# Second feed-forward layer moved into the attention of the following batch, with one softmax division in five moved to ScalarE

## The diff under test

The second feed-forward layer of batch b - 1 is computed in the slots of batch b, by new functions `finish` on TensorE, ScalarE and VectorE and `norm_last` on GpSimd, at places given by a table `FIN`. It uses the buffers of the first layer. `x_all` gets a block of zeros ahead of batch 0, so that the loop's first pass has something to work on, and the last batch is finished behind the attention. The output is stored in pairs of batches between the last iterations. ScalarE divides the steps n with n % 5 == 2 (two row tiles of 256 columns each), GpSimd the others; square of Relu is ScalarE's in this layer as it was in the first. The copy of the query latents into `nqb` is issued at the end of the third iteration of a batch, where it was issued in the fourth.

```diff
+def by_scalar(n):
+    return n % 5 == 2
+FIN = {28: ["c_xt"], 36: ["c_r"], 38: ["c_k"], 43: ["c_v"]}
 # _sequence
+            if 0 <= s < B * G * NS and it < ITERS:
+                for name in FIN.get(s % (G * NS) + CUT, []):
+                    seq.append((name, s // (G * NS)))
+    return seq + [(u, B) for u in FIN_UNITS]
 # sync
 def mid(now):
     ...
+                if now.made is not None and now.g == G - 2:
+                    load_nqb(now.made)
 def head(now):
     ...
-                if new:
-                    load_nqb(now.made)
     ...
             for g in range(G - 1):
                 mid(last_now(g))
+                store(2 * g)
+                store(2 * g + 1)
                 head(after(last_now(g)))
-            with sp.Fori(0, B) as b:
     ...
 # tensor
+            def finish(now, name):
+                c = now.fin
+                if name == "c_xt":
+                    pe.wait_ge(F["xn"], c + 1)
+                    turned(now, name, m_xn)
+                elif name == "c_r":
+                    pe.wait_ge(F["mix"], 2 * c + 1)
+                    by_tiles(now, name, m_xr, wr_s[:])
+                elif name == "c_k":
+                    pe.wait_ge(F["mix"], 2 * c + 2)
+                    features(now, name, wk_s[:], m_xk[:])
+                elif name == "c_v":
+                    pe.wait_ge(F["ka"], c + 1)
+                    by_tiles(now, name, m_kr, wv_s[:])
 def transpose_step(now, n):
-                pe.wait_ge(s_norm, it * NS + n + 1)
+                pe.wait_ge(s_norm[by_scalar(n)], it * NORMS[by_scalar(n)] + normalised_by(n))
     ...
-            with pe.Fori(0, B // 2) as i:
-                ffn(pair_of(i))
+            for name in FIN_UNITS:
+                finish(END, name)
 # scalar
+            def normalise_step(now, n):
+                act.wait_ge(s_linv, now.it * NS + n + 1)
+                p, i = n % NS % P_RING * T, 2 * (n % NS)
+                for j, (a, h, qt, at, w) in enumerate(parts(n % NS)):
+                    cols = probs[:, p + at:p + at + w]
+                    m = act.activation(cols, cols, ACT.Copy, scale=linv[:, i + j:i + j + 1])
+                m.then_inc(s_norm[True], 1)
+            def finish(now, s):
+                c = now.fin
+                if s == 28:
+                    take(now, "c_xt", m_xt[:, 1:T + 1], F["xt"])
+                if s == 30:
+                    act.wait_ge(F["xt"], c + 1)
+                    act.activation(m_xr[:], m_xt[:, 0:T], ACT.Copy, scale=om[:, 0:1]).then_inc(F["prev"], 1)
+                    act.activation(m_xk[:], m_xt[:, 0:T], ACT.Copy, scale=om[:, 1:2]).then_inc(F["prev"], 1)
+                if s == 36:
+                    act.wait_ge(*unit_done(now, "c_r"))
     ...
+                    act.activation(m_sig[:], bank_of(now, "c_r")[:], ACT.Tanh, scale=0.5).then_inc(F["sig"], 1)
+                if s == 38:
+                    act.wait_ge(*unit_done(now, "c_k"))
+                    act.activation(m_kr[:], bank_of(now, "c_k")[:], ACT.Relu).then_inc(F["kr"], 1)
+                    act.wait_ge(F["kr"], c + 1)
+                    act.activation(m_kr[:], m_kr[:], ACT.Square).then_inc(F["ka"], 1)
 def slots(now, some):
     ...
                     exp_step(now, n)
+                    if (n or not now.first) and by_scalar(n - 1):
+                        normalise_step(now, n - 1)
 # gpsimd
 def slots(now, some):
-                    if n or not now.first:
+                    if (n or not now.first) and not by_scalar(n - 1):
                         normalise_step(now, n - 1)
     ...
+                    if now.fin is not None and now.s0 + n == 20:
+                        norm_last(now.fin)
 # vector
+            def finish(now, s):
+                c = now.fin
+                xb = x_all[:, bass.ds(c * T, T)]
+                if s == 19:
+                    dve.wait_ge(s_x2, 1 + G * c)
+                    moments(c, xb, m_xin, m_stats, m_mv, m_var, S0)
+                    variance(c, m_stats, m_mv, m_var, S0)
+                if s == 25:
+                    normalise(c, m_xin, m_xn, m_mv, m_rstd, S0)
+                if s in (32, 33):
     ...
+                if s == 44:
+                    dve.wait_ge(F["sig"], c + 1)
+                    dve.wait_ge(*unit_done(now, "c_v"))
     ...
```

More of the change, by code:

```diff
@@ L69, in moved_by, with normalised_by @@
     return n // 2 + 1
+def by_scalar(n):
+    return n % 5 == 2
+NORMS = {True: NS // 5, False: NS - NS // 5}
+def normalised_by(n):
+    pairs = (n + 3) // 5
+    return pairs if by_scalar(n) else n + 1 - pairs
 PAIR = 20 * 128
@@ L79 @@
 TOP_AT = (54, 55, 56, 58, 59, 62, 63, 64)
+FIN = {28: ["c_xt"], 36: ["c_r"], 38: ["c_k"], 43: ["c_v"]}
+FIN_UNITS = [u for s in sorted(FIN) for u in FIN[s]]
 BATCH_UNITS = [u for s in sorted(MADE) for u in MADE[s]]
@@ L96, in _sequence @@
                     seq.append((name, s // (G * NS) + 1))
-    return seq
+            if 0 <= s < B * G * NS and it < ITERS:
+                for name in FIN.get(s % (G * NS) + CUT, []):
+                    seq.append((name, s // (G * NS)))
+    return seq + [(u, B) for u in FIN_UNITS]
 SEQ = _sequence()
@@ L114 @@
     s0: int = 0
+    fin: object = None
+    fins: int = -1
     first: bool = False
@@ L148, in macaron_kernel @@
         heads = sb("heads", [128, 4 * HG * T + 10 * T])
-        arenas = {"even": probs_t, "odd": heads, "heads": heads}
+        arenas = {"heads": heads}
         used = {stage: 0 for stage in arenas}
@@ L156, in shared @@
             return arena[0:rows, used[stage] - width:used[stage]]
-        def twice(rows, width):
-            return [shared(rows, width, "even"), shared(rows, width, "odd")]
-        x_all = sb("x_all", [128, B * T])
+        x_all = sb("x_all", [128, (B + 1) * T])
         ident = sb("ident", [128, 128])
@@ L179, in macaron_kernel @@
         bank_free = sb("bank_free", [128, 1])
[L182 to L186, removed]
         m_xin, m_xn, m_xk, m_xr, m_kr, m_sig, m_xn2, m_xt2 = (
@@ L238, in macaron_kernel @@
             sem(n) for n in ("s_const", "s_late", "s_x0", "s_xin", "s_cvt", "s_masks", "s_power", "s_wlz"))
-        F = {n: sem(f"s_c_{n}") for n in ("xin", "stat", "mv", "mean", "var", "rstd", "xn", "xtp", "xt", "prev", "mix",
-                                          "r", "k", "kr", "ka", "v", "sig", "gated", "x")}
+        F = {n: sem(f"s_f_{n}") for n in ("xin", "stat", "mv", "mean", "var", "rstd", "xn", "xt", "prev", "mix", "kr",
+                                          "ka", "sig", "gated", "x")}
         M = {n: sem(f"s_m_{n}") for n in ("xin", "stat", "mv", "mean", "var", "rstd", "xn", "xt", "prev", "mix", "kr",
@@ L245, in macaron_kernel @@
                                           "rank", "code", "codel", "onehot", "selb")}
+        s_xz = sem("s_xz")
         s_zero, s_gb = sem("s_zero"), sem("s_gb")
@@ L259, in macaron_kernel @@
         s_ev = {True: sem("s_ev_vector"), False: sem("s_ev_scalar")}
-        s_o, s_linv, s_norm, s_acc, s_linv2, s_n2 = (
-            sem(n) for n in ("s_o", "s_linv", "s_norm", "s_acc", "s_linv2", "s_n2"))
+        s_o, s_linv, s_acc, s_linv2, s_n2 = (
+            sem(n) for n in ("s_o", "s_linv", "s_acc", "s_linv2", "s_n2"))
+        s_norm = {True: sem("s_norm_scalar"), False: sem("s_norm_pool")}
         s_x2 = sem("s_x2")
@@ L274, in macaron_kernel @@
                    "lat1": (M["latc"], 2, 2), "imp": (M["row"], 1, 1), "codes": (M["codel"], 1, 1),
+                   "c_xt": (F["xt"], 1, 1), "c_k": (F["kr"], 1, 1), "c_r": (F["sig"], 1, 1), "c_v": (F["gated"], 1, 1),
                    "tr_q": (M["nq"], 1, 1), "tr_k": (M["ck"], 1, 1), "gather": (M["selb"], 1, 1)}
@@ L280, in number @@
                 return now.made, now.mades
+            if name in FIN_UNITS:
+                return now.fin, now.fins
             return now.it + d, now.its + d
@@ L297, in macaron_kernel @@
         N_LATE = 16 * len(late)
[L298 to L302, removed]
         def loop_now(b, g):
-            return Now(G * b + g, g, g, b, b + 1, 1, NS * g)
+            return Now(G * b + g, g, g, b, b + 1, 1, NS * g, b, 0)
         def last_now(g):
             it = ITERS - G + g
-            return Now(it, it, g, B - 1, last=it == ITERS - 1)
+            return Now(it, it, g, B - 1, None, -1, NS * g, B - 1, B - 1, last=it == ITERS - 1)
         def after(now):
@@ L315, in after @@
             return Now(now.it + 1, now.its + 1, (now.g + 1) % G, now.batch + 1 if over else now.batch,
-                       now.made, now.mades, now.s0 + NS, last=now.made is None and now.its + 1 == ITERS - 1)
+                       now.made, now.mades, now.s0 + NS, now.fin, now.fins, last=now.made is None and now.its + 1 == ITERS - 1)
+        END = Now(ITERS, ITERS, 0, fin=B, fins=B)
         NOW0 = Now(0, 0, 0, 0, None, -1, first=True)
@@ L323, in load_x @@
             def load_x(b, done):
-                sp.dma_start(x_all[:, b * T:(b + 1) * T].rearrange("p (n c) -> p n c", n=NT),
```

(111 more changed lines are left out.)

## The program it belongs to

```python
# x: (8, 512, 128) float32
x = x + 0.5 * ffn(layernorm(x))      # 1: first feed-forward layer
x = x + attn(layernorm(x))           # 2: 16 heads, three attentions mixed by a gate
x = x + 0.5 * ffn(layernorm(x))      # 3: second feed-forward layer, same weights

def ffn(x):                          # C = 128
    x_prev = shift x by one token (zeros first)
    xr = mu_r * x + (1 - mu_r) * x_prev
    xk = mu_k * x + (1 - mu_k) * x_prev
    r = sigmoid(xr @ W_r.T)
    return r * (square(relu(xk @ W_k.T)) @ W_v.T)

def attn(x):
    # latents -> q (32 + 64 rotary), a causal attention on latent keys, one on the 32 tokens
    # with the highest score x @ w_imp, and a causal one on plain keys; softmax in each
    return (g0 * a1 + g1 * a2 + g2 * a3) @ w_proj
```

## Where the time went without the edit

| | us |
|---|---|
| median of 3 runs | 1671.16 |
| the profiled execution's own time | 1674.2 |
| its span in the trace | 1672.6 |
| TensorE busy | 1584.3 (95%) |
| GpSimd busy | 1328.0 (79%) |
| VectorE busy | 1231.6 (74%) |
| ScalarE busy | 966.4 (58%) |
| chain of waits: TensorE's share | 84% |

### One profiled run, no edit

The page is one execution under the profiler, slowest core; times in us unless marked ns, Lnnn a source line. Parts: engine busy times, 40 slices in busy tenths (PEclk is TensorE's granted clock), DMA queues, the critical chain, the costliest instruction groups (busy, mean ns, idle before and its releaser), DMA issues.

```text
span 1672.6 us, 34435 instructions
## 1 busy us (share of the span) xinstructions
PE 1584.3 (95%) x10016; PEld 1035.9 (62%) x10016; DVE 1231.6 (74%) x3425; ACT 966.4 (58%) x2921; POOL 1328.0 (79%) x1255
## 2 busy tenths in 40 slices
PE   3699999999999999999999999999999999999966
PEld 2366666666666666666666666666666666666644
DVE  3487786778767786787777787778866887667658
ACT  1165665666556665656656666566556655566634
POOL 1198887898878898888878898888888888888841
PEclk9599999999999999999999999999999999999978
DMA  2322222221321222122222222221222123222101
GB/s 60 105 54 64 54 75 74 59 53 47 88 65 50 58 74 76 45 53 64 79 58 62 62 52 73 65 64 50 75 71 58 47 56 93 60 57 61 35 1 50
DMA packets 96993, 102.27 MB, mean 61 GB/s; under 512 B 37408, under 2 KB 55072, under 8 KB 96800
## 3 DMA queue, kind: packets, MB, share of 16 engines
q1 hardware_dynamic: 96800, 99.88, 22.8%
HBM read 27.95 MB, written 2.10 MB: 18 GB/s over the span
## 4 chain that ended last, share of the span: by engine, by line
PE 84%; DVE 9%; issue 4%; ACT 1%; SPq 1%; POOL 1%; DMA 0%; DVEq 0%; ACTq 0%; POOLq 0%
PE bank L588 31%; PE bank L609 15%; PE bank L510 10%; PE bank L620 9%; PE bank L506 6%; PE bank L593 2%; PE bank L500 2%; PE bank L631 2%; PE bank L700 2%; DVE negmax L1237 1%; PE bank L642 1%; PE bank L596 1%; PE bank L536 1%; DVE probs_t L1251 1%; PE bank L569 1%
## 5 line engine op out<-in xcount | busy, mean ns | idle before, releaser
L973 POOL TENSOR_SCALAR probs<-probs,linv 128x256 f32<-128x256 f32 (+3 forms) x1024 | 1115.0, 1102 | 226.3 <-DVE linv L1260 220.6
L797 ACT ACTIVATE probs<-bank,negmax 128x256 f32<-128x256 f32 (+3 forms) x1024 | 534.5, 527 | 521.8 <-DVE negmax L1237 410.4
L588 PE MATMUL bank<-heads 96*128 96x128 f32 (+3 forms) x2048 | 670.7, 439 | 7.2 <-issue 7.1
L1237 DVE TENSOR_REDUCE negmax<-bank 128x1 f32<-128x128 f32 (+2 forms) x768 | 367.3, 506 | 197.9 <-PE bank L596 104.5
L588 PEld LDWEIGHTS bank<-heads 96*128 96x128 f32 x2048 | 320.0, 191 | 166.5 <-issue 139.8
L609 PEld LDWEIGHTS bank<-ident,probs 128*128 128x128 f32 x2560 | 290.4, 141 | 164.9 <-issue 127.4
L609 PE MATMUL bank<-ident,probs 128*128 128x128 f32 x2560 | 387.0, 274 | 4.0 <-ACT probs_t L812 1.7
L797 ACT ACTIVATION_READ_ACCUMULATOR probs<-bank,negmax 128x1 f32 x1024 | 203.6, 199 | 0.0
L1251 DVE COPY probs_t<-bank 128x512 f32<-128x512 f32 (+2 forms) x384 | 179.8, 496 | 2.2 <-PE bank L609 2.2
L812 ACT ACTIVATE probs_t<-bank 128x128 f32<-128x128 f32 (+2 forms) x384 | 159.6, 454 | 13.7 <-issue 9.9
L1232 DVE TENSOR_REDUCE negmax<-bank 128x2 f32<-128x512 f32 x128 | 87.9, 687 | 49.6 <-PE bank L593 46.0
(11 more groups left out here) (201 smaller groups left out, 1856.2 us busy)
## 6 DMA issues: line engine op xcount, KB each, us to landing
heads<-heads SPq DMA_DIRECT2D x768, 64.0 KB, 2.0
wcs_s<-in_wc SPq DMA_DIRECT2D x32, 256.0 KB, 3.3
wcw_s<-in_wc SPq DMA_DIRECT2D x32, 256.0 KB, 3.1
heads<-k_out SPq DMA_DIRECT2D x128, 64.0 KB, 2.0
ksh<-s_out SPq DMA_DIRECT2D x384, 4.0 KB, 1.7
wq_s<-in_wq SPq DMA_DIRECT2D x32, 144.0 KB, 2.4
heads<-m_ck SPq DMA_DIRECT2D x32, 128.0 KB, 2.1
x_all<-in_x SPq DMA_DIRECT2D x8, 256.0 KB, 4.0
```

Of the source, the lines that this page charges most:

```text
L588: pe.matmul(o[:, at:at + w], qh[:, h * T + qt * 128:h * T + w], (k1h, kwh)[a][:, h * T:h * T + w], start=(at == 0), stop=False)
L797: m = act.activation(probs[:, p + at:p + at + w], s_bank[S_BANK[n]][:, at:at + w], ACT.Exp, bias=negmax[:, r:r + 1], accum_out=lsum[:, i:i ...
L973: m = pool.tensor_scalar(cols, cols, linv[:, i + j:i + j + 1], None, ALU.mult)
L1237: m = dve.tensor_reduce(negmax[:, r:r + 1], src[:, at:at + w], axis=AX.X, op=ALU.max, negate=True)
```

## On the chip

Run time stayed within half a per cent, up by 0.24%.

The changed kernel took 1676.74 us (median of 18 runs, 1667.05 to 1681.11) beside 1671.7 us (median of 18 runs) for the kernel before: a ratio of 1.0024, 95% interval 1.0012 to 1.0035. By the ratio it is slower by about 4 us (the medians differ by 5), where 1659 us was predicted. The profiled execution took 1678.1 us, its span 1676.3 us.

What follows compares the result with a forecast made beforehand. The prediction took TensorE to bound the loop over batches. From 1671.2 us it took 40 for the shorter closing stage, added 25 for the moved layer and 3 for new waits: 1659 us, range 1651 to 1668.

Steps and rivals of the forecast that it cites:

- the moved layer was to gain 15 us: Feed-forward layer moved from the closing stage into the loop: 40 us removed after the attention, 25 us added in the loop.
- TensorE bounds the loop, so work put on it is paid in full: Loop over batches: TensorE busy 1411.9 of 1425 us; each moved feed-forward batch adds 3.1 us, eight times, +25 us.
- a wait that was named and came: Shared banks in the loop: query product one unit behind chosen scores VectorE must read; within the 3 us allowed for waits.
- The closing stage shrinks by 40 us: After the attention: one batch remains instead of eight in pairs; last add ends about 1628.5 us instead of 1668.6, -40 us.
- the forecast's steps: Closing stage, remaining batch: inverse root 1.1 us, normalise 1.3, transposes 1.1, and so on to gate and add 1.3.
- Relief of GpSimd buys next to nothing: Loop over batches: GpSimd is busy 1221 of 1425 us, but the chain is TensorE work, so relieving it gains almost nothing.
- The earlier copy of the query latents: Loop: issuing this copy earlier gives nothing, since the chain shows no wait for it.
- I allow 3 us of new TensorE waits: Loop: +3 us for fuller ScalarE slots from its divisions and shorter distance between users of the two shared banks.
- ScalarE had 557 us of idle time: Loop: ScalarE's 557 us idle set against 128 divided steps, some 91 us or more of added work.
- The rival named in the prediction: Loop: ScalarE's late exponentials hold TensorE 0.2 us on each of 128 steps, 26 us more, 1682 us; slower given 0.06.
- A chance of 0.06 for slower: Whole kernel: chances given were faster by over 0.2% 0.88, within 0.2% 0.06, slower 0.06.

## Review

### Why the prediction was wrong

**The main cause.** The kernel became 4 us slower because ScalarE divides step 7, and step 2, of the 20 score steps of each iteration by their row sums. With all divisions on GpSimd and the rest of the change kept, it took 1662.9 us where the kernel before took 1671.4 (ratio 0.9941); with the divisions alone moved it took 1688.4 (ratio 1.0100). With ScalarE dividing steps 12 and 17 only, which is half of its divisions, it took 1659.3 us; with step 7 alone 1677.0 us, with step 2 alone 1671.3 us (on another chip, where the kernel before took 1672.8). By the ratios step 7 alone costs about 14.6 us and step 2 alone 8.9, all four steps together about 14; why together less than the sum stays open. So the prediction had the moved layer right in the main and failed for the moved divisions. That 1659.3 is also the predicted number is partly luck: the moved layer was to gain 15 us, and without any division on ScalarE 8.5 were measured (9.9 by the ratio).

**TensorE bounds the loop, so work put on it is paid in full: right.** The moved layer was priced at 3.1 us for each of eight batches, 25 us. With all divisions on GpSimd, each iteration that holds it grew by 3.5 us, and the last one, over two iterations, by 3.75: 28.3 us. A little of that is a wait that was named and came: a query product now stands one unit behind the chosen scores in the shared banks and waits for VectorE, 0.2 us eight times, 1.5 us in all.

**The closing stage shrinks by 40 us: right.** From the last copy of the attention's sum to the end it fell from 63.3 to 21.0 us, by 42.3. The one batch that is left took 13.4 us from the inverse root to the last add, where the forecast's steps add up to 14.3.

**Relief of GpSimd buys next to nothing: right.** It was busy 223 us less, and between 100 and 1600 us TensorE's matrix work shows no wait for it, before or after. The earlier copy of the query latents was rightly given nothing; TensorE has no wait for it in either trace.

**The step that failed: "I allow 3 us of new TensorE waits", and the reason given for it, that ScalarE had 557 us of idle time.** The loop grew by 45.6 us, of which the moved layer is 28.3; the other 17 us stand where the prediction had 3. By the starts of the 32 copies of the attention's sum, in us:

| iterations | before | after | all divisions on GpSimd |
|---|---|---|---|
| seven with the moved layer's products | 324.6 | 349.2 | 349.2 |
| the seven that follow | 342.8 | 344.9 | 342.9 |
| the seven after those | 330.8 | 331.8 | 330.8 |
| six with the loop's branch | 304.2 | 319.3 | 309.0 |
| the last four | 174.1 | 176.9 | 175.8 |

Most of it lies in the six iterations that hold the loop's branch. They grew by 15.1 us: 4.8 us with all divisions on GpSimd too, of which these runs explain only a part (five of their six stretches around the branch ran at a mean clock of 0.86, four before), and 10.3 us only with ScalarE's divisions. Three things are in the 15.1 us. The pause at the branch: 15.6 us in total after, 11.0 before, 11.1 with all divisions on GpSimd. The wait for ScalarE's copy out of PSUM of `v1`, the values of the attention on latent keys, which stands behind the two divisions of step 2: 0.7 us, six times here (4.2 us) and once outside. And the granted clock behind the pause. The 12 us around each branch, from about 3 us before TensorE resumes to 9 behind, before (two of the six; the others are 0.86, 1.00, 0.86 and 0.86):

```profile
286.00:298.00 12.00, 9.97 (x50) 5.99 (x50) 9.82 (x32) 6.81 (x21) 8.05 (x7) 1.00 0.12 29
479.00:491.00 12.00, 9.95 (x43) 5.75 (x42) 8.88 (x30) 5.84 (x18) 7.01 (x7) 0.86 0.11 27
...
```

and after (columns: busy us of TensorE, its weight loads, VectorE, ScalarE, GpSimd, each with its instructions; granted clock; DMA share; GB/s):

```profile
291.00:303.00 12.00, 9.61 (x32) 5.85 (x31) 7.89 (x25) 5.19 (x18) 5.60 (x6) 0.72 0.12 29
491.80:503.80 12.00, 9.48 (x41) 5.57 (x40) 8.71 (x29) 6.11 (x18) 6.68 (x7) 0.86 0.12 29
691.10:703.10 12.00, 9.31 (x47) 5.79 (x46) 9.56 (x32) 7.19 (x22) 7.75 (x8) 1.00 0.13 31
889.00:901.00 12.00, 9.21 (x32) 5.42 (x30) 7.74 (x25) 5.18 (x16) 5.58 (x6) 0.72 0.12 29
1089.50:1101.50 12.00, 9.42 (x31) 5.72 (x30) 7.65 (x24) 4.92 (x15) 5.32 (x6) 0.72 0.12 29
1290.60:1302.60 12.00, 9.33 (x39) 5.35 (x38) 8.48 (x29) 5.89 (x18) 6.45 (x7) 0.86 0.12 29
```

Part of these stretches runs at the lower of TensorE's two levels (1.2 instead of 2.4 GHz), and more of it after: the mean is 0.81 against 0.91. As an estimate from these rows, 12 us times the missing share, summed, is 13.4 us after and 6.7 before; with 4.6 us of pauses and 4.2 of waits, these 6.7 us more come to 15.5 us, against the 15.1 measured. What it costs is in the durations of these iterations after: 51.3 us at a granted clock of 1.00, 52.6 and 52.8 at 0.86, 54.1, 54.1 and 54.4 at 0.72. A mean of 0.72 came three times in six behind pauses of 2.4 to 2.8 us in the changed kernel, three times in six with the divisions alone moved, twice with step 7 alone, never in the kernel before, with all divisions on GpSimd, or with steps 12 and 17; but once with step 2 alone, whose pauses are short. That a longer pause makes it likelier fits these counts; it is not shown by itself.

The mechanism of the longer pause is one that a count of idle time cannot show. That step 7's division makes it is shown by the runs; how, is a reading of the traces. ScalarE's two divisions (0.9 us) delay its copy of transposed values by 0.8 us. TensorE's matrix work does not wait for that copy, as it is still 0.7 us early. But TensorE's sequencer, which hands out instructions ahead of the engine, seems to: the fetch of the code behind the branch starts 1.1 to 1.2 us behind the end of the copy at eleven of the twelve branches of the two kernels, and so about 0.2 instead of 0.5 to 0.96 us before the matrix work runs out. The Trainium skill, in "Runtime: NRT & Kernel Launch", section "Instruction fetch mechanics", says that a taken branch to code that is not held makes the engine wait until a DMA has brought that page. The traces agree: TensorE resumes 1.5 to 1.7 us behind the end of a 16 KB packet on the instruction queue, at all six branches of either kernel.

**The rival named in the prediction** (ScalarE's exponentials come late after each divided step and hold TensorE 0.2 us on each of 128 steps, 1682 us) had the right engine, but the wrong price and place. It priced 26 us; the divisions cost 14 us with the moved layer and 17 without. The exponentials hold TensorE no more than before (its weight loads wait for them 19.4 us between 100 and 1550 us before, and 15.4 us between 100 and 1630 us after); what comes late are ScalarE's copies out of PSUM, at two slots, and half of the 128 steps cost nothing that the runs can tell from zero. A chance of 0.06 for slower was too little for it.

### What to carry to other kernels

Idle time of an engine is no licence to add work to it: look at what stands right behind the new work in its queue, and who needs that. Be most careful in the last slots before a device loop's closing branch: here a copy that came 0.8 us later, and still in time for the engine, came with a pause 0.8 us longer at each pass. When two changes come together, price each with its own worst case; here one gave 8.5 us and the other took 14.

### What the runs showed of the hardware

- TensorE paused at every closing branch of the loop, 1.5 to 2.9 us in all seven kernels. A copy that ended 0.7 us before the engine needed it, instead of 1.5, came with a pause 0.8 us longer on the mean (2.6 against 1.8 us).
- The time of this kernel varies by 14 us over 18 runs, with mean granted clocks between 0.973 and 0.982; the two executions with the highest clock, 0.982 and 0.981, took 1672.1 and 1667.1 us, the three with 0.973 and 0.974 took 1678.6 to 1681.1 us.
- ScalarE's scaled copy of 128x256 float32 from SBUF to SBUF took 503 ns on the mean, and two of them in a row 0.89 us; one of GpSimd's divisions (128 to 512 columns) in the changed kernel took 1172 ns on the mean.
